# A Mamba scan kernel: every fourth unit's decay written to the SBUF ring instead of PSUM

**Profile.** How to read it: one execution, slowest core, us unless ns; L and a number is a source line. 1 busy time by engine, 2 the same in 40 slices (tenths; PEclk the granted TensorE clock), 3 DMA queues, 4 the chain that set the end, 5 groups by cost and what they waited for, 6 DMA issues and landing times. The chain is left out here.

```text
span 8932.9 us, 122160 instructions
## 1 busy us (share of the span) xinstructions
PE 8134.2 (91%) x30116; PEld 2887.5 (32%) x30116; DVE 7607.8 (85%) x9313; ACT 6009.5 (67%) x10074; POOL 6440.9 (72%) x3744
## 2 busy tenths in 40 slices
PE   2999999999999999999999999999969979979998
PEld 1222222222222222222222222222215545545554
DVE  4889899999999999999988999999867757758888
ACT  2777777777777777777776777767736645546666
POOL 0788888888888888888888888888865523333333
PEclk9999999999999999999999999999969989989999
DMA  6777777777777777777776777777758865556553
GB/s 146 186 187 190 191 198 192 196 196 197 200 189 201 200 192 193 199 198 192 195 197 185 200 193 198 197 194 197 192 143 194 187 183 148 148 129 142 121 126 92
DMA packets 869415, 1609.36 MB, mean 180 GB/s; under 512 B 81857, under 2 KB 247617, under 8 KB 858370
## 3 DMA queue, kind: packets, MB, share of 16 engines
q1 hardware_dynamic: 862594, 1530.05, 67.9%
q10 hardware_dynamic: 4608, 50.33, 1.3%
q0 software_dynamic: 1792, 25.17, 0.7%
HBM read 1345.18 MB, written 260.05 MB: 180 GB/s over the span
## 5 line engine op out<-in xcount | busy, mean ns | idle before, releaser
L789 POOL TENSOR_TENSOR p<-h,c_t 128x1024 f32<-128x1024 f32 x1536 | 3645.0, 2376 | 714.4 <-DVE h L753 693.4
L753 DVE TENSOR_TENSOR_SCAN h<-da,hst,ps_x 128x512 f32<-128x512 f32 x2304 | 2813.2, 1263 | 0.0
L745 DVE TENSOR_TENSOR ps_x<-ps_x,b_t 128x512 f32<-128x512 f32 x2304 | 1483.3, 689 | 458.6 <-PE ps_x L414 445.8
L414 PE MATMUL ps_pp<-xin,taps 96*128 96x512 f32 (+1 forms) x4608 | 1699.0, 608 | 29.0 <-ACT xin L702 29.0
L414 PE MATMUL ps_x<-dtx,xsel 32*128 32x512 f32 x4608 | 1407.0, 664 | 201.2 <-DVE h L753 201.2
L600 ACT ACTIVATE da<-dtb,a_neg 128x512 f32<-128x512 f32 x2304 | 1526.2, 711 | 69.6 <-issue 50.7
L789 POOL TENSOR_TENSOR dxb<-dxb,b_t 128x512 f32<-128x512 f32 x768 | 1019.5, 1327 | 152.3 <-DMA dxb<-dx_rows 151.7
L753 DVE TENSOR_TENSOR_SCAN h<-ps_x,hst,dxb 128x512 f32<-128x512 f32 x768 | 939.8, 1265 | 105.3 <-ACT ps_x L600 101.1
L414 PEld LDWEIGHTS ps_pp<-xin,taps 96*128 96x128 f32 (+1 forms) x4608 | 565.8, 162 | 1127.7 <-issue 1033.3
L414 PE MATMUL ps_pp<-xa,wm 128*128 128x512 f32 (+3 forms) x2048 | 752.9, 701 | 169.8 <-ACT zs L605 147.8
L414 PE MATMUL ps_y<-p,ysel 128*32 128x512 f32 x6144 | 864.1, 636 | 6.0 <-POOL p L789 6.0
(11 more groups left out here) (155 smaller groups left out, 12409.8 us busy)
## 6 DMA issues: line engine op xcount, KB each, us to landing
dtb<-dt_rows SPq DMA_DIRECT2D x3072, 256.0 KB, 5.2
dxb<-dx_rows SPq DMA_DIRECT2D x768, 256.0 KB, 4.7
dt_rows<-dt SPq DMA_DIRECT2D x192, 256.0 KB, 3.6
dx_rows<-dtx SPq DMA_DIRECT2D x192, 256.0 KB, 5.1
b_xt<-in_x SPq DMA_DIRECT2D x32, 1536.0 KB, 13.2
b_dl<-delta_chunks SPq DMA_DIRECT2D x32, 1536.0 KB, 17.8
spectrum<-b_fa SPq DMA_DIRECT2D x128, 384.0 KB, 6.1
b_at<-spectrum SPq DMA_DIRECT2D x64, 768.0 KB, 8.8
```

The source lines that it names most:

```text
L414: return nc.tensor.matmul(out, lhsT, rhs, start=start, stop=stop)
L745: nc.vector.tensor_tensor(bu[:, j, :], bu[:, j, :], b_t[:, par, b, :], ALU.mult)\
L753: ins = nc.vector.tensor_tensor_scan(h[:, s % NH, j, :], decay[:, j, :], bu[:, j, :], hst[:, 2 * s + j:2 * s + j + 1], ALU.mult, ALU.add)
L789: return nc.gpsimd.tensor_tensor(out, a, b, op)
```

**Timings so far.**

| | before |
|---|---|
| median of 3 runs | 8970.54 us |
| the profiled execution, its span | 8934.85 us, 8932.9 us |
| busy in the whole span | TensorE 8134.2, VectorE 7607.8, GpSimd 6440.9, ScalarE 6009.5 us |
| busy from 600 to 6500 us (5900 us in the scan stage) | TensorE 5552.30, VectorE 5375.14, GpSimd 5117.10, ScalarE 4293.36 us |
| granted TensorE clock in that stretch | 0.97 of full speed |

**Reference program.**

```python
def step(h, inp):
    dt_t, x_t, B_t, C_t = inp
    da = jnp.exp(dt_t[..., None] * A)                          # the decay
    h = da * h + (dt_t * x_t)[..., None] * B_t[:, None, :]     # the scan
    y = jnp.einsum('bdn,bn->bd', h, C_t)
    return (h, y)
# 16 images, 4096 positions, 192 channels (di), 16 states for each channel
_, ys = jax.lax.scan(step, h0, xs)
```

**Change tried.** The decay of a fourth unit is written into the ring da as that of any other unit. The ring keeps its three places, and these are now counted over all units, not over the ordinary ones alone. ScalarE therefore computes every decay one unit ahead (at step s that of unit s + 1), and may start it once unit s - 2 has been scanned; before, an ordinary decay needed unit s - 3 scanned and a fourth unit's decay was computed at its own step. The scan of a fourth unit reads both inputs, da and dxb, from SBUF.

```diff
-                    wait(act, h_ready, i * UN + sv - (1 if by_pool(sv) else NDA))
+                    wait(act, h_ready, i * UN + sv - (NDA - 1))
                     for j in range(2):
-                        at = ps_x[:, sv % 2, j, :] if by_pool(sv) else da[:, before(sv) % NDA, j, :]
-                        ins = nc.scalar.activation(at, dtb[:, sv % NDT, j, :], ACT.Exp,
+                        ins = nc.scalar.activation(da[:, sv % NDA, j, :], dtb[:, sv % NDT, j, :], ACT.Exp,
                                                    scale=a_neg[:, 2 * sv + j:2 * sv + j + 1])
                     ins.then_inc(da_ready, 1)
...
-                        if S and by_pool(s):
-                            decay(r, s)
-                        if S and s + 1 < UN and not by_pool(s + 1):
+                        if S and s + 1 < UN:
                             decay(r, s + 1)
...
+                            decay = da[:, s % NDA, :, :]
                             if by_pool(s):
-                                decay, bu = px, dxb[:, slot, :, :]
+                                bu = dxb[:, slot, :, :]
                                 wait(dve, u_pool, 2 * (r * UP + (s // 4 + 1)))
                             else:
-                                decay, bu = da[:, before(s) % NDA, :, :], px
+                                bu = px
                                 wait(dve, x_ready, done + 1)
```

**Forecast.** VectorE was taken to bound the scan stage, with GpSimd close behind. Hold-ups of 743 us, less 106 us of old wait and 140 us swallowed by other waits, left about +500 us: 9470 us predicted, range 9180 to 9850.

**Effect.** Slower: a run takes 3.6% more time than it did.

The changed kernel takes 9279.45 us (median of 4 runs, 9278.03 to 9312.44), the kernel before 8964.14 us (median of 4). The recorded ratio is 1.036 with a 95% interval of 1.0325 to 1.0394 (recorded ratios here are not exactly the quotients of the medians). By the medians the kernel is 315 us slower.

A forecast was written before the change was run, and what follows sets the result against it.

The forecast's parts named there:

- VectorE sets the pace in the scan stage: Scan stage before the change: VectorE is the limit, busy 5375 of 5900 us, with GpSimd close behind at 5117.
- A scan with both inputs in SBUF is held up beside GpSimd: Fourth unit's scans: the change makes 768 of them two-SBUF-input instructions, which contend with GpSimd instructions that read SBUF.
- The size of the hold-up: Fourth unit's scan pairs: 1.29 us for the first scan, half as often for the second, 743 us over 384 pairs.
- The rival: Fourth unit's scan fetches its second SBUF input without excluding GpSimd: about 8870 us; faster by over 0.5% had chance 0.11.
- The late decay: Wait before the fourth unit's scan, 97.9 us in the scan stage: removed, saving about 106 us over all 768 scans.
- What VectorE's other waits swallow: VectorE's waits for TensorE's ps_x, 393 us: estimated to swallow 140 us of the added time.
- ScalarE has slack for the shorter ring: ScalarE computing the decays: claimed to have slack for the shorter ring; no size of its own given.
- GpSimd as a limit: Scan stage: if scans and dtx exclude GpSimd, its time becomes 6018 us in the 5900, a few per cent lost.

**Why the direction and the size were forecast rightly, and which terms were not.**

**VectorE sets the pace in the scan stage: right.** It was busy 5375 of 5900 us before. After the change it is busy 8302.4 us of the 9276.3 us span, and the whole slowdown can be accounted for on it. With most of GpSimd's product of h and C left out of the kernel before, that kernel took 8702.46 us. In its profiled execution the span fell by 232.1 us and VectorE's product dtx (dt * x, both inputs in SBUF) by 239.7 us, so that gain lies on VectorE as well.

**A scan with both inputs in SBUF is held up beside GpSimd: right, and this is the main cause.** The fourth unit's scans went from 1265 to 2265 ns each, 768.7 us for 768 scans, while the ordinary scans, with one input in PSUM, stayed at 1261 ns. With only the fourth unit's decay moved from PSUM to SBUF, on top of a shorter ring of decays, the kernel took 9326.65 us; with that shorter ring alone 9011.36 us, beside 8976.11 us for the kernel before on that chip. With GpSimd's product of h and C cut to 32 of 512 positions, the same two-SBUF scans took 1429 ns. In the changed kernel every scan of this kind that began with no GpSimd instruction under way (272 of 768) took at most 1272 ns, and every other one at least 1960 ns. The Trainium skill, "SBUF — State Buffer", section "Who interferes with whom", says that a VectorE instruction with two SBUF inputs contends with a GpSimd instruction that reads SBUF. By that rule, the traces agree, for the scan as for the plain product; no run here separates GpSimd's reads from its writes.

**The size of the hold-up: right on average, and in part by luck.** It was read from the one product with two SBUF inputs that the kernel already had, dtx, 1947 ns on average with a minimum of 656, and taken as 1.29 us for the first scan of a unit's pair and half of that for the second: 0.97 us on average. It measured 1.00 us. But the split over the pair was the other way round: against the kernel before, the first scan grew by 0.66 us and the second by 1.34 us. In 195 of 384 pairs the first scan ran free, GpSimd's product of h and C began beside it, and the second scan stood until that product had ended and took about 3.3 us. With the decay in SBUF but computed late, at the unit's own step, the first scan took 2.50 us and the second 2.19 us, so the split changes with the timing of the two engines. Nor is dtx held up as a scan is: in the kernel before, 34 of its 192 instructions stood behind three GpSimd instructions in a row, 5.07 to 5.47 us each, and they made 157 of the 244 us that dtx lost to hold-ups. No scan took more than 3.36 us. Without those 34 the mean of dtx less its minimum is 0.55 us over the whole span.

**The rival, that the scan reads its second SBUF input without shutting GpSimd out: wrong.** It would have given about 8870 us, with the scans at 1.26 us; they took 2.27.

**The late decay, about 106 us to be won: right on VectorE, with no gain to show for it.** The wait in front of the fourth unit's scans fell from 105.3 us to nothing. But with the decay in SBUF the time was 3.69% over before when it was still computed late (3.21 to 4.16%) and 3.6% over when it was computed early (3.25 to 3.94%), so the win is not visible in the time. Computed late but in SBUF, it cost the scans 40.0 us of idle time and not 105.3.

**What VectorE's other waits swallow: the term that was mis-sized.** The forecast took 140 us off for the waits on TensorE's spread of dt * x (ps_x), with no working to say why 140 of the 393 us. The idle time in front of the product on ps_x fell by 217.4 us (458.6 to 241.2). Another 74.1 us, for which the forecast had no term, came from VectorE's other groups: 24.3 us from 60 small copies of normalisation coefficients, 543 ns each before and 139 after, 7.8 us from dtx, 6.2 us from the product on ps_x, and the rest in small parts. So the forecast was 743 - 106 - 140, about +500 us, and the profile shows 768.7 - 351.2 - 74.1 = +343.4 us; by the medians it is 315 us. The time lay inside the range, in its lower part. The likely reading is that TensorE goes on while VectorE stands in a held-up scan, so that the wait for its next tile is shorter and 217 of the 769 us of hold-up only take the place of waits that were there already. The fall of that wait is measured; that it is the hold-up that shortens it was not tried by itself.

**ScalarE has slack for the shorter ring: right.** With the ring shortened alone the ratio was 1.0022 (0.999 to 1.0054); ScalarE waited for free places, and no ordinary scan waited for a decay.

**GpSimd as a limit: not reached.** The forecast's bound for perfect interleaving added the scans to GpSimd's busy time, and counted a few per cent from that. GpSimd's busy time did grow, by 447.5 us, since it is held up in its turn, but it still waited 750.8 us for h.

**What to carry to other kernels.**

Where GpSimd is busy most of the time, look at where VectorE's inputs lie before moving one from PSUM to SBUF: here the same scan took 1265 ns with one input in PSUM and 2265 ns with both in SBUF. An instruction of that kind that the kernel already has shows that there is a price, and its mean less its minimum a rough size: here 1.29 us against 1.00 us measured. Look at its distribution before using the mean, and at what GpSimd runs beside it: here a few instructions behind three of GpSimd's made most of the hold-up, and no scan met that. The existing instruction is itself worth freeing, as dtx stood for some 240 us of the kernel before. Then ask what idle time of the same engine the hold-up replaces: here 1.00 us for each of 768 scans made 768.7 us, and the kernel became only 315 us slower, as 105.3 us of an old wait fell away with the change and other waits and groups gave back most of the rest.

**What the runs showed of the hardware beyond what was expected.**

The two engines took turns around a pair of scans: a scan of 2.04 us, a GpSimd operation of 2.19 us (1.2 us when free) and a scan of 2.22 us, each ending 1.07 to 1.08 us after the one that held it up. No scan took longer than 3.36 us from 2000 to 5000 us. The plain product with two SBUF inputs, dtx, did not always get its turn. It took up to 5.81 us in the same stretch, and the timeline of that one shows three GpSimd instructions go by while it stood:

```profile
4114.65 5.81 DVE L777 TENSOR_TENSOR dtx<-dt,xs 128x512 f32<-128x512 f32 x1
4114.06 2.34 POOL L787 TENSOR_TENSOR p<-h,c_t 128x1024 f32<-128x1024 f32 x1
4116.36 2.33 POOL L787 TENSOR_TENSOR p<-h,c_t 128x1024 f32<-128x1024 f32 x1
4118.66 1.25 POOL L787 TENSOR_TENSOR lg<-lg,ab 128x512 f32<-128x512 f32 x1
```

Two products p and one lg stood beside all 34 of the long dtx before (5.07 to 5.47 us) and all 7 after (5.80 to 5.81 us). With the ring of decays shortened alone dtx took 2397 ns on average in the scan stage (1947 before). Why GpSimd's next instruction went first here, and not around the scans, was not tried.

TensorE's clock was touched as well, on average from 0.956 to 0.939 of full speed. In one run of units after the change the windows show it (us, then busy us of PE, PEld, DVE, ACT and POOL, then the clock, DMA share and GB/s):

```profile
3000.00:3065.00 65.00, 62.30 (x228) 18.00 (x228) 63.01 (x61) 48.30 (x77) 58.52 (x31) 0.97 0.70 191
3065.00:3080.00 15.00, 9.04 (x24) 2.18 (x20) 14.51 (x14) 6.19 (x10) 13.84 (x8) 0.66 0.78 208
```

In the 15 us in which VectorE is busy almost throughout and TensorE only 9.04 us, the granted clock averages 0.66. In steps of 5 us, TensorE was busy for 0.81, 3.22 and 5.00 us and the clock was 0.88, 0.50 and 0.59, so in the middle step it was at the lower level, 1.2 GHz. A slower TensorE is not what made the kernel slower, since VectorE waited less for ps_x than before. With GpSimd's product of h and C cut in both kernels, the changed one stayed 205 us behind; whether the clock has a share in that gap is open.
